# A fused MetaFormer layer on eight cores: weight transfers reordered, warm-up products in groups, order lists remade

**Profiler page.** The page is one execution under the profiler, slowest core; times in us unless marked ns, Lnnn a source line. Parts: engine busy times, 40 slices in busy tenths (PEclk is TensorE's granted clock), DMA queues, the critical chain, the costliest instruction groups (busy, mean ns, idle before and its releaser), DMA issues. The chain is left out here.

```text
span 236.3 us, 4873 instructions; the slowest of 8 cores (233.8 to 236.3 us)
## 1 busy us (share of the span) xinstructions
PE 217.1 (92%) x1604; PEld 170.8 (72%) x1604; DVE 173.1 (73%) x576; ACT 166.9 (71%) x437; POOL 138.7 (59%) x128
## 2 busy tenths in 40 slices
...
GB/s 150 278 285 316 308 36 4 3 0 3 0 0 3 1 3 0 3 1 4 0 0 3 1 44 3 0 44 4 46 28 16 47 0 46 46 40 8 44 75 71
DMA packets 3864, 11.60 MB, mean 49 GB/s; under 512 B 432, under 2 KB 560, under 8 KB 3600
## 3 DMA queue, kind: packets, MB, share of 16 engines
...
...
## 5 line engine op out<-in xcount | busy, mean ns | idle before, releaser
L670 ACT ACTIVATE part<-bank,gv 128x128 f32<-128x128 f32 x175 | 48.4, 397 | 20.1 <-DVE gv L1219 9.5
L1230 DVE SCALAR_TENSOR_TENSOR part<-bank,gv,part 128x128 f32<-128x128 f32 x196 | 53.9, 340 | 3.3 <-ACT part L670 3.1
L924 PE MATMUL bank<-weh,xh 128*128 128x512 f32 x98 | 41.7, 425 | 2.5 <-DVE part L1230 2.5
L491 POOL TENSOR_TENSOR part<-part 128x512 f32<-128x512 f32 (+1 forms) x25 | 31.7, 1268 | 15.1 <-DVE part L1230 15.1
L926 PE MATMUL bank<-weh,xl 128*128 128x512 f32 x98 | 38.9, 396 | 0.0
L925 PE MATMUL bank<-wel,xh 128*128 128x512 f32 x98 | 38.8, 396 | 0.0
L508 ACT ACTIVATE j<-bank,small 32x384 f32<-32x384 f32 (+5 forms) x48 | 30.5, 676 | 2.7 <-PE bank L734 1.6
L818 PE MATMUL bank<-x1h,wch 128*128 128x256 f32 (+1 forms) x120 | 30.0, 287 | 0.0
L819 PE MATMUL bank<-x1h,wcl 128*128 128x256 f32 (+1 forms) x120 | 29.3, 281 | 0.0
L462 POOL TENSOR_TENSOR tp_l<-tp_l_f,tp_h 128x384 fp32r<-128x384 f32 (+1 forms) x8 | 8.8, 1105 | 34.5 <-ACT tp_h L550 25.5
L924 PEld LDWEIGHTS bank<-weh,xh 128*128 128x128 f32 x98 | 18.8, 192 | 10.4 <-issue 7.5
(11 more groups left out here) (160 smaller groups left out, 482.0 us busy)
## 6 DMA issues: line engine op xcount, KB each, us to landing
...
x_in<-in_x SPq DMA_DIRECT2D x4, 448.0 KB, 17.4
wcl_f<-in_wide SPq DMA_DIRECT2D x1, 1764.0 KB, 20.3
x_in<-in_x SPq DMA_DIRECT2D x4, 384.0 KB, 16.1
wggs<-in_wggs SPq DMA_DIRECT2D x1, 1200.5 KB, 17.3
wel_f<-in_expert SPq DMA_DIRECT2D x1, 512.0 KB, 8.0
xl_f<-in_expert_b SPq DMA_DIRECT2D x1, 512.0 KB, 9.7
small<-in_small SPq DMA_DIRECT2D x1, 356.5 KB, 6.7
```

Of the source, the lines that this page charges most:

```text
L491: nc.gpsimd.tensor_tensor(own[:, :, 0:2, :], own[:, :, 0:2, :], own[:, :, 2:4, :], ALU.add)\
L670: last = nc.scalar.activation(part[:, place, e, :], bank(f"low{i}", u)[:, e * C:(e + 1) * C], ACT.Copy, scale=gv[u % 2][:, i, e:e + 1])
L924: nc.tensor.matmul(dst, xh[o][:, own], weh[:, half], start=True, stop=False)
L1230: return nc.vector.scalar_tensor_tensor(out=sums[:, place, :], in0=src, scalar=weight[:, e:e + 1], in1=onto, op0=ALU.mult, op1=ALU.add)
```

**Timings so far.**

| | before |
|---|---|
| median of 3 runs (lowest, highest) | 237.49 us (236.04, 238.01) |
| the profiled execution's own time | 238.05 us |
| span of its slowest core (all cores) | 236.3 us (233.8 to 236.3) |
| busy, share of the span | PE 92%, DVE 73%, ACT 71%, POOL 59% |
| KB per transfer: x_in (two forms), small | 448.0, 384.0, 356.5 |
| KB per transfer: wggs, wide, wide's rest, experts (two) | 1200.5, 1764.0, 220.5, 512.0 and 512.0 |
| wide, wggs, small: us from issue to landing | 20.3, 17.3, 6.7 |
| GB/s in the first six slices of 5.9 us | 150, 278, 285, 316, 308, 36 |

**Task.**

```python
x = x + conv(_ln_c(x), ...)      # LayerNorm over channels, then the gated block
t = _to_tokens(x)                # (64, 784, 128)
t = t + ffn(_ln_t(t), ...)       # LayerNorm per token, then 2 of 8 experts

def conv(x):                     # cbr: 1x1 convolution, scale, shift, relu
    theta, phi = cbr(x, th_w), cbr(x, ph_w)             # (b, 32, 784)
    Gs = einsum('bci,bcj->bij', theta, phi)             # (b, 784, 784)
    Gs_joint = cbr(concat([Gs^T, Gs], 1), ggs_w)        # ggs_w: (196, 1568)
    ys = concat([mean(cbr(x, gxs_w), 1), Gs_joint], 1)
    x = sigmoid(bn(ws2_w @ cbr(ys, ws1_w))) * x         # a gate per pixel
    ...                                                  # the same with channels
    return sigmoid(W_yc) * x                            # a gate per channel

def ffn(x):
    top_p, top_i = top_k(softmax(x @ router_w + router_b), 2)
    top_p = top_p / sum(top_p)
    expert_out = einsum('bnd,edc->bnec', x, expert_w) + expert_b
    return einsum('bnk,bnkc->bnc', top_p, take(expert_out, top_i))
```

**Change tried.** The transfers are issued in another order: both halves of unit 1's x come before `small`, wggs straight behind it, unit 2's x around the wide weights, and the expert weights after these. 16 of the 42 warm-up products stay at the start; 20 more follow as five steps fill.0 to fill.4 in TensorE's list, and a sixth step, fill.5, with 4 products stands in the last unit's part of the list. The wait for `small` moves from the end of the warm-up to the first step that reads it. The order lists of POOL, ACT, PE and DVE and the list of banks are new throughout; of these only the starts, and of PE's also the end, are shown.

```diff
@@ -32,7 +32,9 @@
 MT, MIXES = 112, 7
 IC, IS = C // 4, S // 4
 DS, DC = (1 + IS) // 4, (1 + IC) // 4
-WARM_UP = 42
+WARM_UP = 16
+FILL = 4
+FILLS = 6
 E = 8
 HALF = E // 2
...
+FREED.update({f"fill{k}": ("fill_done", k + 1) for k in range(FILLS)})
...
 SP_ORDER = """
-load.0/0 load.1/0 small_in/0 expert_in/0 load.0/1 load.1/1 wggs_in/0 wide_in/0 load.0/2 load.1/2 load.0/3 load.1/3
+load.0/0 load.1/0 load.1/1 load.0/1 small_in/0 wggs_in/0 load.1/2 load.0/2 wide_in/0 expert_in/0 load.0/3 load.1/3
 store.0/0 store.1/0 store.2/0 store.0/1 store.1/1 store.2/1 store.0/2 store.1/2 store.2/2 store.0/3 store.1/3
 store.2/3 store.3/3
 """
 POOL_ORDER = """
-rstd1.0/0 rstd1.1/0 rstd1.2/1 tp_low.0/0 tp_low.1/0 wide_low.0/0 rstd1.2/2 tp_low.0/1 wide_low.1/0 tp_low.1/1
-rstd1.2/3 x1_low.0/0 x1_low.1/0 tp_low.0/2 tp_low.1/2 x1_low.0/1 x1_low.1/1 x2_add/0 rstd2.2/0 tp_low.0/3 tp_low.1/3
...
+rstd1.0/0 rstd1.1/0 rstd1.2/1 tp_low.0/0 tp_low.1/0 rstd1.2/2 wide_low.0/0 tp_low.0/1 tp_low.1/1 wide_low.1/0
+x1_low.0/0 x1_low.1/0 rstd1.2/3 tp_low.0/2 x1_low.0/1 tp_low.1/2 x1_low.1/1 x2_add/0 rstd2.2/0 x1_low.0/2 tp_low.0/3
...
 ACT_ORDER = """
-norm1_high/0 y_copy.0.0/0 y_copy.1.0/0 y_copy.0.1/0 y_copy.1.1/0 tp_relu.0/0 tp_relu.1/0 gx_relu.0/0 tp_high.0/0
-norm1_high/1 tp_high.1/0 joint_relu.0.0.0/0 joint_relu.0.0.1/0 gx_relu.1/0 joint_relu.0.1.0/0 y_copy.0.0/1
-y_copy.1.0/1 y_copy.0.1/1 y_copy.1.1/1 joint_relu.0.1.1/0 joint_relu.1.0.0/0 joint_relu.1.0.1/0 joint_relu.1.1.0/0
...
+norm1_high/0 y_copy.0.0/0 y_copy.1.0/0 y_copy.0.1/0 y_copy.1.1/0 tp_relu.0/0 tp_relu.1/0 norm1_high/1 tp_high.0/0
+tp_high.1/0 gx_relu.0/0 y_copy.0.0/1 y_copy.1.0/1 y_copy.0.1/1 gx_relu.1/0 y_copy.1.1/1 joint_relu.0.0.0/0
+joint_relu.0.0.1/0 joint_relu.0.1.0/0 joint_relu.0.1.1/0 tp_relu.0/1 tp_relu.1/1 joint_relu.1.0.0/0 joint_relu.1.0.1/0
...
 PE_ORDER = """
-y.0.0/0 y.1.0/0 y.0.1/0 y.1.1/0 tp.0/0 tp.1/0 tt.0/0 tt.1/0 gx/0 mix/0 y.0.0/1 joint.0.0/0 joint.0.1/0 centre/0
-y.1.0/1 y.0.1/1 y.1.1/1 joint.1.0/0 joint.1.1/0 tp.0/1 hid.0/0 tp.1/1 hid.1/0 gx/1 tt.0/1 tt.1/1 zs/0 mix/1 y.0.0/2
-y.1.0/2 y.0.1/2 y.1.1/2 joint.0.0/1 joint.0.1/1 joint.1.0/1 joint.1.1/1 gx/2 tp.0/2 hid.0/1 tp.1/2 tt.0/2 chan.0/0
...
-high.10/1 high.11/1 high.0/2 low.0/2 low.1/2 high.1/2 y2.0/3 high.2/2 low.2/2 y2.1/3 high.3/2 y2.2/3 y2.3/3 low.3/2
-high.4/2 low.4/2 high.5/2 low.5/2 logit/3 low.6/2 rlogit/3 low.7/2 low.8/2 low.9/2 high.6/2 high.7/2 high.8/2 low.10/2
-high.9/2 low.11/2 high.10/2 high.11/2 low.0/3 low.1/3 high.0/3 high.1/3 high.2/3 low.2/3 low.3/3 high.3/3 high.4/3
-high.5/3 low.4/3 low.5/3 low.6/3 low.7/3 high.6/3 low.8/3 high.7/3 high.8/3 low.9/3 high.9/3 low.10/3 high.10/3
-low.11/3 high.11/3 low.12/3 high.12/3
+fill.0/0 fill.1/0 fill.2/0 fill.3/0 fill.4/0 y.0.0/0 y.1.0/0 y.0.1/0 y.1.1/0 tp.0/0 tp.1/0 tt.0/0 tt.1/0 gx/0 mix/0
+y.0.0/1 y.1.0/1 y.0.1/1 y.1.1/1 tp.0/1 joint.0.0/0 joint.0.1/0 joint.1.0/0 joint.1.1/0 tp.1/1 hid.0/0 tt.0/1 tt.1/1
+y.0.0/2 y.1.0/2 gx/1 mix/1 hid.1/0 centre/0 y.0.1/2 y.1.1/2 zs/0 joint.0.0/1 joint.0.1/1 joint.1.0/1 joint.1.1/1 gx/2
+hid.0/1 tp.0/2 tp.1/2 chan.0/0 hid.1/1 tt.0/2 chan.1/0 zs/1 y.0.0/3 gram/0 y.1.0/3 tt.1/2 gram_turn/0 chan.2/0 jc/0
...
+low.11/1 y2.0/3 high.9/1 low.0/2 high.10/1 y2.1/3 high.11/1 high.0/2 low.1/2 low.2/2 low.3/2 high.1/2 y2.2/3 low.4/2
+high.2/2 y2.3/3 high.3/2 low.5/2 high.4/2 logit/3 high.5/2 high.6/2 rlogit/3 low.6/2 low.7/2 low.8/2 high.7/2 high.8/2
+low.9/2 low.10/2 high.9/2 high.10/2 low.11/2 high.11/2 fill.5/0 high.0/3 high.1/3 low.0/3 high.2/3 low.1/3 low.2/3
+low.3/3 high.3/3 low.4/3 high.4/3 low.5/3 low.6/3 low.7/3 high.5/3 high.6/3 high.7/3 high.8/3 low.8/3 low.9/3 low.10/3
+low.11/3 high.9/3 high.10/3 low.12/3 high.11/3 high.12/3
 DVE_ORDER = """
-stats1.0/0 moments1.0/0 stats1.1/0 bias1.0/0 moments1.1/0 scales/0 bias1.1/0 norm1/0 stats1.2/1 moments1.2/1
-tp_tok.0/0 tp_tok.1/0 bias1.2/1 norm1/1 mix_high/0 mix_low/0 expert_shift/0 wide_high.0/0 stats1.2/2 moments1.2/2
-rest_weights/0 wide_high.1/0 bias1.2/2 norm1/2 tp_tok.0/1 tp_tok.1/1 expert_centre/0 zmin/0 stats1.2/3 mix_high/1
...
+stats1.0/0 moments1.0/0 stats1.1/0 bias1.0/0 moments1.1/0 norm1/0 bias1.1/0 stats1.2/1 moments1.2/1 scales/0 bias1.2/1
+tp_tok.0/0 tp_tok.1/0 norm1/1 stats1.2/2 mix_high/0 moments1.2/2 mix_low/0 bias1.2/2 norm1/2 wide_high.0/0 tp_tok.0/1
+tp_tok.1/1 wide_high.1/0 expert_shift/0 stats1.2/3 mix_high/1 mix_low/1 rest_weights/0 expert_centre/0 zmin/0 gain/0
+x1.0/0 x1.1/0 x1_rest/0 rest_low/0 moments1.2/3 bias1.2/3 norm1/3 zmin/1 tp_tok.0/2 gain/1 x1.0/1 tp_tok.1/2
...
 BANKS = """
-y00/0=0 y10/0=1 y01/0=2 y11/0=3 tp0/0=4 tp1/0=5 tt0/0=6 tt1/0=7 gx/0=0 mix/0=1 y00/1=2 joint000/0=3 joint001/0=4
...
+fill0/0=0 fill1/0=1 fill2/0=2 fill3/0=3 fill4/0=4 y00/0=5 y10/0=6 y01/0=7 y11/0=0 tp0/0=1 tp1/0=2 tt0/0=3 tt1/0=4
...
             pe.wait_ge(sem("ones_set"), 1)
             for _ in range(WARM_UP):
                 nc.tensor.matmul(banks[0][:, 0:T], ones[:, :], ones[:, :], start=True, stop=True)
-            pe.wait_ge(sem("small_loaded"), 16)
+            def fill(k, u):
+
+                free(pe, f"fill{k}", u)
+                for _ in range(FILL):
+                    last = nc.tensor.matmul(bank(f"fill{k}", u)[:, 0:T], ones[:, :], ones[:, :], start=True, stop=True)
+                last.then_inc(sem("fill_done"), 1)
 
             def experts_centre(u):
 
+                pe.wait_ge(sem("small_loaded"), 16)
                 pe.wait_ge(sem("avg_set"), 2)
                 pe.wait_ge(sem("we_shifted"), 1)
                 for i in range(2):
@@ -705,6 +714,8 @@
                     .then_inc(sem("centre_filled"), 1)
 
             def y_turn(b, q, u):
+                if (b, q, u) == (0, 0, 0):
+                    pe.wait_ge(sem("small_loaded"), 16)
                 need(pe, f"y_ready{q}", u, 1)
                 free(pe, f"y{b}{q}", u)
                 j0, jn = QUART[q]
@@ -931,7 +942,7 @@
             def high_half(i, u):
                 products(f"high{i}", i, slice(512, 1024), u).then_inc(sem("high_filled"), 1)
 
-            run(PE_ORDER, dict(centre=experts_centre, y=y_turn, tp=theta_phi, gx=gx, tt=tp_turn, mix=mixed,
+            run(PE_ORDER, dict(fill=fill, centre=experts_centre, y=y_turn, tp=theta_phi, gx=gx, tt=tp_turn, mix=mixed,
                                joint=joint, hid=hidden, zs=space_logit, chan=channels, gram=gram_first,
                                gram_turn=gram_turn, jc=joint_c, hc=hidden_c, cz=channel_logit,
                                cgb=channel_spread, y2=y2_turn, logit=logits, rlogit=router, low=low_half,
```

More of the change, by code:

```diff
@@ L81 @@
     low_read=LAST, high_gated=LAST, half_sum=ADDS, token_ready=ADDS, stat1=8, stat2=8, we_centred=2,
-    router_centred=1)
+    router_centred=1, fill_done=FILLS)
 FREED = {"gx": ("gx_ready", 2), "mix": ("mix_lo_ready", 1), "zs": ("szlogit_ready", 1), "gram": ("gram_ready", 2),
@@ L121 @@
-x_low.2/3 x_low.3/3 add.2/2 add.3/2 add.4/2 add.5/2 add.0/3 add.1/3 add.2/3 add.3/3 add.4/3 add.5/3 add.6/3
+rstd1.0/0 rstd1.1/0 rstd1.2/1 tp_low.0/0 tp_low.1/0 rstd1.2/2 wide_low.0/0 tp_low.0/1 tp_low.1/1 wide_low.1/0
+x1_low.0/0 x1_low.1/0 rstd1.2/3 tp_low.0/2 x1_low.0/1 tp_low.1/2 x1_low.1/1 x2_add/0 rstd2.2/0 x1_low.0/2 tp_low.0/3
+x_low.0/0 x_low.1/0 x1_low.1/2 tp_low.1/3 x2_add/1 rstd2.2/1 add.0/0 x1_low.0/3 x_low.2/0 add.1/0 x_low.3/0 x_low.0/1
+x1_low.1/3 add.2/0 x2_add/2 x_low.1/1 rstd2.2/2 x_low.2/1 add.3/0 add.4/0 add.5/0 x_low.3/1 add.0/1 x2_add/3 add.1/1
@@ L122 @@
+rstd2.2/3 add.2/1 x_low.0/2 x_low.1/2 add.3/1 add.4/1 x_low.2/2 add.5/1 x_low.3/2 add.0/2 x_low.0/3 add.1/2 x_low.1/3
+add.2/2 add.3/2 x_low.2/3 add.4/2 x_low.3/3 add.5/2 add.0/3 add.1/3 add.2/3 add.3/3 add.4/3 add.5/3 add.6/3
 """
 ACT_ORDER = """
-norm1_high/0 y_copy.0.0/0 y_copy.1.0/0 y_copy.0.1/0 y_copy.1.1/0 tp_relu.0/0 tp_relu.1/0 gx_relu.0/0 tp_high.0/0
-norm1_high/1 tp_high.1/0 joint_relu.0.0.0/0 joint_relu.0.0.1/0 gx_relu.1/0 joint_relu.0.1.0/0 y_copy.0.0/1
-y_copy.1.0/1 y_copy.0.1/1 y_copy.1.1/1 joint_relu.0.1.1/0 joint_relu.1.0.0/0 joint_relu.1.0.1/0 joint_relu.1.1.0/0
@@ new lines @@
+tp_high.1/0 gx_relu.0/0 y_copy.0.0/1 y_copy.1.0/1 y_copy.0.1/1 gx_relu.1/0 y_copy.1.1/1 joint_relu.0.0.0/0
+joint_relu.0.0.1/0 joint_relu.0.1.0/0 joint_relu.0.1.1/0 tp_relu.0/1 tp_relu.1/1 joint_relu.1.0.0/0 joint_relu.1.0.1/0
+joint_relu.1.1.0/0 tp_high.0/1 hid_relu.0/0 joint_relu.1.1.1/0 y_copy.0.0/2 tp_high.1/1 norm1_high/2 hid_relu.1/0
+gx_relu.0/1 y_copy.1.0/2 y_copy.0.1/2 space_exp/0 y_copy.1.1/2 joint_relu.0.0.0/1 joint_relu.0.0.1/1
+joint_relu.0.1.0/1 joint_relu.0.1.1/1 x1_high.0/0 joint_relu.1.0.0/1 joint_relu.1.0.1/1 x1_high.1/0 rest_high/0
@@ new lines @@
+gx_relu.1/1 joint_relu.1.1.0/1 joint_relu.1.1.1/1 tp_relu.0/2 hid_relu.0/1 chan_relu.0/0 hid_relu.1/1 tp_relu.1/2
+chan_relu.1/0 space_exp/1 y_copy.0.0/3 gram_copy.0/0 y_copy.1.0/3 gram_copy.1/0 tp_high.0/2 gx_relu.0/2 gx_relu.1/2
+jc_relu/0 x1_high.0/1 rest_high/1 chan_relu.2/0 x1_high.1/1 tp_high.1/2 hc_relu/0 joint_relu.0.0.0/2
```

(47 more changed lines are left out.)

68 lines of the change are left out of this document (33 added, 35 removed).

**Forecast.** TensorE was taken to wait for data and run slow up to the first joint products, then be almost always busy. Earlier mixing 2.5 plus clock 2.5 made 5 us off 237.5: 232.5 us, range 228.5 to 237.5.

**Outcome.** New time over old: 0.9738, so faster.

| | before | after |
|---|---|---|
| median of 6 runs (lowest, highest) | 237.91 us (236.04, 239.63) | 231.9 us (229.92, 232.78) |
| ratio, 95% interval | | 0.9738 [0.9704, 0.9773] |
| span of the slowest core, profiled run (all cores) | 236.3 us, core 4 (233.8 to 236.3) | 230.1 us, core 6 (227.3 to 230.1) |
| span, median of the eight cores | 234.3 us | 227.6 us |
| wggs, small: us from issue to landing | 17.3, 6.7 | 13.5, 9.6 |

The kernel is 6.0 us faster. Seven of the eight cores of after lie within 0.7 us of each other; core 6 is 2.1 us behind the next one and sets the time, so core 6 and core 2, one of the seven, are both shown.

What follows compares the result with a forecast made beforehand.

Steps and rivals of the forecast that it cites:

- The wait for wggs: Before mixing on TensorE: wggs lands near 18 us, mixing starts near 19, 2.5 us earlier, with a gap under 1 us.
- Unit 1's statistics: On DVE before mixing: they run near 11 to 12 us instead of 16.23, tp_tok done near 18.5 to 19.
- The clock: TensorE at 20 to 30 us: most of the slow-clock stretch goes, another 2 to 3 us.
- No more counted for the lists: Later DVE work: the remade lists cost or win a microsecond that can't be read, so nothing was added.
- The warm-up and small: At TensorE's start: six fewer products of 0.29 us each only free TensorE; later small takes most of that back.
- The slower way it named: DVE's late scales delay theta/phi, TensorE idles, clock falls, tail DVE waits: 240.5 us; chance of over 1% slower 0.09.

**Why the prediction was right in its size and wrong in one of its two terms.**

**The main cause.** The kernel went from 237.91 to 231.9 us through two things, the first of which pays only with the second. The experts' transfer behind wggs lets mixing start about 3 us earlier, at 18.5 instead of 21.4 us in the median of the eight cores: with the transfer alone put back, mixing started at 20.8 us and the changed kernel took 235.17 us, 3.3 us more. The remade lists, with the other loads and the groups of ones, then hold that lead and add to it: with the transfer alone moved and the old lists kept, the kernel took 241.38 us, against 238.03 for the kernel before beside it. On two cores without a slow stretch before 210 us the time from mixing to the end fell from 212.3 to 209.1 us, and TensorE's idle time in it from 16.4 to 13.7 us. Of these 2.7 us, 0.75 stand ahead of the first gated expert sum (the first step on DVE that weighs an expert's output) and 1.9 behind it. Which single step of the lists brings them was not separated, nor the lists from the other loads. On cores whose clock would fall late, four products of ones add about 1.5 us: without them five of eight cores took 109.6 to 109.7 us behind the first gated sum, and with them all eight took 108.1 to 108.2.

**The wait for wggs: right on seven cores of eight.** The prediction took 2.5 us off the start of mixing, from the 2.82 us wait, with wggs landing near 18 us and mixing near 19. The median of the eight cores went from 21.43 to 18.51 us, 2.9 us, with no wait for wggs left. Seven of eight cores started between 18.2 and 18.9. The slowest core started at 20.69, though, only 0.9 us ahead of the slowest core before (21.63).

**Unit 1's statistics: right.** They were to run near 11 to 12 us instead of 16.23, so as not to hold up tp_tok, the copy that mixing reads. They ran at 11.25, and tp_tok waits for TensorE. They gave no second gain: with the experts alone moved, which brings unit 1's x earlier too (its statistics start at 12.2 to 12.9 us on the eight cores), mixing began at 18.2 to 19.1 us as well. With unit 1's x early but the experts ahead of wggs again, it began at 19.8 to 21.3 us. The early statistics without the early wggs thus gained little. Wggs early with the statistics late was not run, so whether mixing needed them is not shown.

**The clock: this term failed.** The prediction counted another 2 to 3 us because most of the slow stretch at 20 to 30 us (0.81 and 0.51 granted) would go, with its 3.4 us of lost work. The stretch had not cost that much. From mixing to the first gated expert sum the slowest core before took 104.6 us; core 1, at 1.00 all that way, took 103.5, and core 5, with 0.79 and 0.86 in that stretch, 103.4. That is at most 1.1 us. Where the clock was full, TensorE idled instead: 2.95 us on core 1 in this part, 1.61 us on the slowest core.

Nor did the slow clock leave the slowest core. It left 20 to 30 us, but with the change core 6 had 0.71 at 15 to 20 us. It needed 6.47 us for the products from 14.22 us to the start of mixing, and core 2 of the same run needed 4.84 for the same ones: 1.6 us. So in the traced runs the slowest core won nothing by the early clock. The step left out that the time is that of the worst of eight cores, and one slow core is enough. In five of the six timed runs of the changed kernel the slowest core spanned 230.1 to 231.0 us; the sixth, with no core above 228.1, was the fastest at 229.92 us. Only one of the six has a trace, so that the others were slow in the same way is likely and not shown. Core 1, which had no slow stretch to lose before 210 us, still gained 5.9 us, from 233.9 to 228.0.

What the clock did give back came late and stood in no term: before, four cores, the slowest among them, had 0.72 at 192 to 198 us and took 109.7 to 110.1 us behind the first gated sum, the other four 108.8 to 108.9. With the change no core had this stretch.

**No more counted for the lists: too little.** The prediction gave the lists a microsecond more or less. With everything of the change but the experts' place, the kernel is already 2.9 us faster than before, and without the rest of the change the earlier mixing is worth nothing. Of these 2.9 us, the slowest cores of the two traces differ by 2.7 us, and 2.0 of that stands behind the first gated sum, where the late slow stretch is gone. This second half has nearly the size of the clock term that failed. That the sum of 5 us came close to the measured 6.0 is therefore luck.

**The warm-up and small: right.** Six fewer products were to bring almost nothing, with the later small taking it back. Theta and phi start at 14.4 to 15.1 us on the seven cores that lie together, and at 14.3 to 15.0 before.

**The slower way it named** had TensorE idle early behind the scales, the clock fall, and DVE waits in the tail. The early idling and the fall came on one core, after waits for small (1.36 us) and ScalarE's normalised tile (1.16 us), and not for the scales. The tail waits did not come: behind the first gated sum TensorE idled 13.5 us on core 1 before and 11.5 on core 2 after.
